# Attention with its eight banks shared out anew: three one-bank places for maxima, four banks for scores by key

### What is the reference?

```python
x = x + 0.5 * ffn(layernorm(x))      # x @ kernel + bias + low-rank additions
x = x + attn(layernorm(x))
x = x + 0.5 * ffn(layernorm(x))

def attn(x):                          # q, k, v: (2, 32 heads, 1024, 16)
    scores = einsum('bhqd,bhkd->bhqk', q, k) / sqrt(16)
    scores = where(causal, scores, -inf)
    out = einsum('bhqk,bhkd->bhqd', softmax(scores), v)
    return out.transpose(0, 2, 1, 3).reshape(2, 1024, 512) @ Wo.T + bo
```

### What does the change do?

Each of a job's two heads gets a place of its own, one bank wide, and a semaphore event of its own; there are three places in banks 0 to 2. Scores by key get four banks, 3 to 6. The pieces below the diagonal are cut anew so that every bank holds equal parts, which one reduction instruction takes: EDGE (four parts of 128 columns) and MID (two of 256) in place of LOW, MID and HIGH. The `top` tile has two more slots, which the maxima of EDGE fill. The number of matmul columns for maxima stays the same. A diagonal job, whose two heads are interleaved, waits for both of its places before it starts.

```diff
-LOW = [("one", e, ((0, 3, 0, 384), (0, 1, 0, 128))) for e in range(2)]
-MID = [("one", e, ((0, 2, 0, 256), (1, 2, CH, 256))) for e in range(2)]
+EDGE = [("one", e, tuple((c, q, c * CH + (q - 1) * P, P) for c in range(2) for q in (1, 3))) for e in range(2)]
+MID = [[("one", e, tuple((c, q, c * CH, 2 * P) for q in (2, 3))) for e in range(2)] for c in range(2)]
 FULL = [("one", e, ((1, q, 0, CH),)) for q in range(CT) for e in range(2)]
-HIGH = [("one", e, ((1, 3, CH, 384), (1, 1, CH, 128))) for e in range(2)]
 DIAGONAL = [[("diag", c, r) for r in range(PAIRS)] for c in range(2)]
 
 
-RING = [("turn", 1)] + LOW + MID + DIAGONAL[0] + FULL[0:2] + [("turn", 0)] + FULL[2:8] + HIGH + DIAGONAL[1]
-FIRST = LOW + MID + DIAGONAL[0] + FULL[0:2] + [("turn", 0)] + FULL[2:8] + HIGH + DIAGONAL[1]
+RING = [("turn", 1)] + EDGE + MID[0] + DIAGONAL[0] + FULL[0:2] + [("turn", 0)] + FULL[2:8] + MID[1] + DIAGONAL[1]
+FIRST = RING[1:]
...
+def place_count(jobs):
+    return sum(1 if job[0] == "turn" else 2 for job in jobs)
...
+RING_AT = [place_count(RING[:n]) for n in range(len(RING))]
+FIRST_AT = [place_count(FIRST[:n]) for n in range(len(FIRST))]
+NR, NF = place_count(RING), place_count(FIRST)
...
-EXP_BANKS = 3
-assert NE % EXP_BANKS == 1 and NPACK == EXP_BANKS and NS % PBUF == 0
+EXP_BANKS = 4
+assert NE % EXP_BANKS == 0 and NS % PBUF == 0
...
-        PLACES, EXP_BANK, O_BANK = 2, 4, 7
+        PLACES, EXP_BANK, O_BANK = 3, 3, 7
+        assert NPACK == PLACES
...
-        top = sb("top", [P, 5, HG * CT])
-        BELOW, DIAG_OF, BEFORE = (0, 3), (1, 2), 4
+        top = sb("top", [P, 7, HG * CT])
+        BELOW, DIAG_OF, EDGE_OF, BEFORE = (0, 5), (1, 4), (2, 3), 6
...
-            def maxima(job, place):
-                banks = ps[:, 2 * place:2 * place + 2, :]
+            def maxima(job, r, place):
+
+                bank = ps[:, place, :]
                 if job[0] == "diag":
-                    _, c, r = job
-                    dst = kinds(DIAG_OF[c], 1, 1)[:, :, r, 0, :]
-                    dve.tensor_reduce(dst, banks.rearrange("p e (q n) -> p e q n", n=P), AX.X,
-                                      ALU.max).then_inc(place_taken.sem, 1)
-                elif job in MID:
-                    _, e, parts = job
-                    dst = kinds(BELOW[0], BELOW[1] - BELOW[0], 2)[:, e, :, :, parts[0][1]]
-                    dve.tensor_reduce(dst, banks.rearrange("p r (c n) -> p r c n", c=2), AX.X,
-                                      ALU.max).then_inc(place_taken.sem, 1)
+                    _, c, pair = job
+                    dst, n = kinds(DIAG_OF[c], 1, 1)[:, r, pair, 0, :], CT
                 else:
                     _, e, parts = job
-                    at = 0
-                    for c, q, a, w in parts:
-                        kind = BEFORE if a == 0 and c == 1 else BELOW[c]
-                        last = dve.tensor_reduce(kinds(kind, 1, 1)[:, e, :, 0, q], banks[:, :, at:at + w], AX.X, ALU.max)
-                        at += w
-                    last.then_inc(place_taken.sem, 1)
+                    n = len(parts)
+                    if n == 4:
+                        dst = kinds(EDGE_OF[0], 1, 2)[:, e, r, :, 1::2]
+                    elif n == 2:
+                        dst = kinds(BELOW[parts[0][0]], 1, 1)[:, e, r, 0, 2:4]
+                    else:
+                        dst = kinds(BEFORE, 1, 1)[:, e, r, 0, parts[0][1]:parts[0][1] + 1]
+                src = bank.rearrange("p (c q n) -> p c q n", c=2, q=2) if n == 4 and job[0] == "one" else \
+                    bank.rearrange("p (q n) -> p q n", q=n)
+                dve.tensor_reduce(dst, src, AX.X, ALU.max).then_inc(place_taken.sem, 1)
...
+                maxima(job, 0, place)
+                dve.wait_ge(*place_made[n + 1])
+                maxima(job, 1, (place + 1) % PLACES)
+                for c in range(2):
+                    if job == JOIN_AT[c]:
+                        join(n + 1, c)
...
-            def top_scores(e, r, part, at, place, pack):
-
-                c, q, a, w = part
-                return pe.matmul(ps[:, 2 * place + r, at:at + w], q_pack[pack][rows_of(e, KROWS), c, r, q * P:(q + 1) * P],
-                                 k_pack[pack][rows_of(e, KROWS), r, a:a + w], start=True, stop=True)
+            def top_scores(e, r, parts, place, pack):
+
+                at = 0
+                for c, q, a, w in parts:
+                    mm = pe.matmul(ps[:, place, at:at + w], q_pack[pack][rows_of(e, KROWS), c, r, q * P:(q + 1) * P],
+                                   k_pack[pack][rows_of(e, KROWS), r, a:a + w], start=True, stop=True)
+                    at += w
+                mm.then_inc(place_made.sem, 1)
...
+                places = (place, (place + 1) % PLACES)
                 for half in range(2):
                     a = (0, HALF)[half]
                     for e in range(2):
-                        to = ps[:, 2 * place + e, :].rearrange("p (q n) -> p q n", q=CT)[:, :, a:P]
+                        to = ps[:, places[e], :].rearrange("p (q n) -> p q n", q=CT)[:, :, a:P]
                         above = hide[rows_of(e, HALF), ((0, 2), (1, 0))[half][e], a:P]
                         pe.matmul(to, pick[rows_of(e, HALF), (half + e) % 2, :],
                                   above.unsqueeze(1).to_broadcast([HALF, CT, P - a]), start=half == 0, stop=False)
                 for q in range(CT):
                     keys = slice(c * CH + q * P, c * CH + (q + 1) * P)
                     for e in range(2):
-                        mm = pe.matmul(ps[:, 2 * place + e, q * P:(q + 1) * P],
+                        mm = pe.matmul(ps[:, places[e], q * P:(q + 1) * P],
                                        q_pack[pack][rows_of(e, KROWS), c, r, q * P:(q + 1) * P],
                                        k_pack[pack][rows_of(e, KROWS), r, keys], start=False, stop=q == CT - 1)
-                mm.then_inc(place_made.sem, 1)
+                        if q == CT - 1:
+                            mm.then_inc(place_made.sem, 1)
...
-                    if EXPS[2 * k][1] == EXPS[2 * k + 1][1]:
+                    same = EXPS[2 * k][1] == EXPS[2 * k + 1][1]
+                    if same:
                         exp_scores(u, r, 2 * k, 0)
-                        place_free(ring_at(u, n))
-                        diagonal_scores(job[1], job[2], place, pack)
-                        exp_scores(u, r, 2 * k + 1, 0)
                     else:
                         both_banks(u, r, k)
-                        place_free(ring_at(u, n))
-                        diagonal_scores(job[1], job[2], place, pack)
+                    place_free(at)
+                    place_free(at + 1)
+                    diagonal_scores(job[1], job[2], place, pack)
+                    if same:
+                        exp_scores(u, r, 2 * k + 1, 0)
                     return
                 _, e, parts = job
                 assert EXPS[2 * k][1] == EXPS[2 * k + 1][1] == 1 - e
-                widths = [part[3] for part in parts]
-                place_free(ring_at(u, n))
-                top_scores(e, 0, parts[0], 0, place, pack)
-                exp_scores(u, r, 2 * k, 0)
-                if len(parts) == 2:
-                    top_scores(e, 0, parts[1], widths[0], place, pack)
-                mm = top_scores(e, 1, parts[0], 0, place, pack)
-                if len(parts) == 1:
-                    mm.then_inc(place_made.sem, 1)
-                exp_scores(u, r, 2 * k + 1, 0)
-                if len(parts) == 2:
-                    top_scores(e, 1, parts[1], widths[0], place, pack).then_inc(place_made.sem, 1)
+                for n in range(PAIRS):
+                    place_free(at + n)
+                    top_scores(e, n, parts, (place + n) % PLACES, pack)
+                    exp_scores(u, r, 2 * k + n, 0)
```

More of the change, by code:

```diff
@@ L775, in _ @@
                 chunk(i)
-LOW = [("one", e, ((0, 3, 0, 384), (0, 1, 0, 128))) for e in range(2)]
-MID = [("one", e, ((0, 2, 0, 256), (1, 2, CH, 256))) for e in range(2)]
+EDGE = [("one", e, tuple((c, q, c * CH + (q - 1) * P, P) for c in range(2) for q in (1, 3))) for e in range(2)]
+MID = [[("one", e, tuple((c, q, c * CH, 2 * P) for q in (2, 3))) for e in range(2)] for c in range(2)]
 FULL = [("one", e, ((1, q, 0, CH),)) for q in range(CT) for e in range(2)]
-HIGH = [("one", e, ((1, 3, CH, 384), (1, 1, CH, 128))) for e in range(2)]
 DIAGONAL = [[("diag", c, r) for r in range(PAIRS)] for c in range(2)]
-RING = [("turn", 1)] + LOW + MID + DIAGONAL[0] + FULL[0:2] + [("turn", 0)] + FULL[2:8] + HIGH + DIAGONAL[1]
-FIRST = LOW + MID + DIAGONAL[0] + FULL[0:2] + [("turn", 0)] + FULL[2:8] + HIGH + DIAGONAL[1]
+RING = [("turn", 1)] + EDGE + MID[0] + DIAGONAL[0] + FULL[0:2] + [("turn", 0)] + FULL[2:8] + MID[1] + DIAGONAL[1]
+FIRST = RING[1:]
 LAST = [("turn", 1)]
 JOIN_AT = {0: DIAGONAL[0][-1], 1: DIAGONAL[1][-1]}
-NR, NF = len(RING), len(FIRST)
-assert NR % 2 == 0 and NF % 2 == 1
+def place_count(jobs):
[3 more added lines that the diff above has]
```

(79 more changed lines are left out.)

### Where does the old version spend its time?

How to read it: one execution, slowest core, us unless ns; L and a number is a source line. 1 busy time by engine, 2 the same in 40 slices (tenths; PEclk the granted TensorE clock), 3 DMA queues, 4 the chain that set the end, 5 groups by cost and what they waited for, 6 DMA issues and landing times. The chain is left out here.

```text
span 867.6 us, 17665 instructions
## 1 busy us (share of the span) xinstructions
PE 791.5 (91%) x5392; PEld 499.8 (58%) x5392; DVE 592.5 (68%) x813; ACT 411.1 (47%) x823; POOL 229.7 (26%) x441
## 2 busy tenths in 40 slices
PE   6889999899878899999999999999999999699997
PEld 4767778687655554444444444444444442588886
DVE  4476655655528788888888888888888840656763
ACT  2222213122120477777777777777776774222120
POOL 4323223331200121122221222112211221436441
PEclk9999999999995699999999999999999995799999
DMA  9746163361497536754577545774457017447711
GB/s 287 226 111 196 60 167 139 110 169 63 104 274 91 67 46 85 102 77 68 69 88 100 70 66 64 99 96 66 65 72 101 16 63 158 94 113 152 179 62 48
DMA packets 81886, 92.91 MB, mean 107 GB/s; under 512 B 43148, under 2 KB 44684, under 8 KB 81852
## 3 DMA queue, kind: packets, MB, share of 16 engines
q1 hardware_dynamic: 81852, 92.50, 53.2%
HBM read 56.97 MB, written 34.87 MB: 106 GB/s over the span
## 5 line engine op out<-in xcount | busy, mean ns | idle before, releaser
L973 ACT ACTIVATE b_probs<-ps 128x512 f32<-128x512 f32 (+2 forms) x640 | 312.5, 558 | 156.6 <-PE ps L1103 151.4
L1025 DVE TENSOR_REDUCE b_top<-ps 128x2 f32<-128x1024 f32 (+2 forms) x256 | 232.5, 954 | 25.9 <-PE ps L1074 25.3
L958 POOL TENSOR_SCALAR_AFFINE_SELECT b_probs<-b_probs 128x256 f32<-128x256 f32 x256 | 101.1, 406 | 373.8 <-ACT b_probs L973 371.1
L1103 PE MATMUL ps<-b_q_pack,b_k_pack 50*128 50x512 f32 (+1 forms) x480 | 137.4, 401 | 0.2
L1074 PE MATMUL ps<-b_k_pack,b_q_pack 48*128 48x512 f32 (+3 forms) x400 | 100.2, 370 | 9.7 <-DVE b_top L1025 9.7
L1013 DVE TENSOR_REDUCE b_top<-ps 128x8 f32<-128x1024 f32 x64 | 77.1, 1223 | 39.6 <-PE ps L1089 39.6
L1119 PE MATMUL ps<-b_probs,b_v_pack 128*17 128x512 f32 (+1 forms) x960 | 101.4, 494 | 0.2
L1074 PEld LDWEIGHTS ps<-b_k_pack,b_q_pack 48*128 48x128 f32 x400 | 60.7, 191 | 64.4 <-DVE b_top L1025 45.9
L1103 PE MATMUL ps<-early_q_pack,early_k_pack 50*128 50x512 f32 (+3 forms) x288 | 86.6, 428 | 2.8 <-ACT b_probs L973 2.6
L1103 PEld LDWEIGHTS ps<-b_q_pack,b_k_pack 50*128 50x128 f32 x480 | 66.2, 185 | 39.2 <-ACT b_probs L973 37.8
L1074 PE MATMUL ps<-early_k_pack,early_q_pack 48*128 48x512 f32 (+3 forms) x240 | 64.0, 395 | 14.6 <-DVE b_top L1025 8.3
(11 more groups left out here) (126 smaller groups left out, 1210.7 us busy)
## 6 DMA issues: line engine op xcount, KB each, us to landing
q_scr<-a_parts SPq DMA_DIRECT2D x16, 512.0 KB, 4.1
k_scr<-a_parts SPq DMA_DIRECT2D x16, 512.0 KB, 2.8
b_q_pack<-q_scr SPq DMA_DIRECT2D x60, 128.0 KB, 5.5
b_k_pack<-k_scr SPq DMA_DIRECT2D x60, 128.0 KB, 6.0
early_q_pack<-q_scr SPq DMA_DIRECT2D x36, 128.0 KB, 5.5
early_k_pack<-k_scr SPq DMA_DIRECT2D x36, 128.0 KB, 5.8
v_scr<-a_v_tile SPq DMA_DIRECT2D x16, 272.0 KB, 5.4
a_x_in<-x SPq DMA_DIRECT2D x16, 256.0 KB, 2.8
```

Of the source, the lines that this page charges most:

```text
L958: pool.affine_select(out=diagonal, in_=diagonal, compare_op=ALU.is_ge, fill=0.0, base=0, pattern=[[0, PAIRS], [1, P]], channel_multiplier= ...
L973: act.activation(probs[:, s % PBUF, e, pairs[0]:pairs[-1] + 1, 0:w], ps[:, exp_bank(r, j), 0:len(pairs) * w].rearrange("p (r n) -> p r n", ...
L1025: last = dve.tensor_reduce(kinds(kind, 1, 1)[:, e, :, 0, q], banks[:, :, at:at + w], AX.X, ALU.max)
L1103: mm = pe.matmul(ps[:, exp_bank(r, j), n * w:(n + 1) * w], k_pack[r][rows_of(e, SROWS), pairs[n], kt * P:(kt + 1) * P], q_pack[r][rows_of( ...
```

### How fast was the old version?

| what | value |
|---|---|
| time, median of 3 runs (lowest, highest) | 875.79 us (875.07, 884.22) |
| profiled execution: its own time, its span | 869.31 us, 867.6 us |
| busy share of the span: PE, DVE, ACT, POOL | 91%, 68%, 47%, 26% |
| busy in the stretch 500 to 600 us, inside attention: PE, DVE, ACT | 94.48, 83.12, 73.98 us of 100 |
| granted TensorE clock, mean; in that stretch | 0.956; 1.00 |
| maxima, L1025 (LOW, FULL, HIGH): 256 instructions | 232.5 us busy, idle before them 25.9 us |
| maxima of diagonals, L1013: 64 instructions | 77.1 us busy, idle before them 39.6 us |
| exponentials, L973: 640 instructions | 312.5 us busy, idle before them 156.6 us |

### Faster or slower?

Slower: a run takes 4.0% more time than it did.

The changed kernel takes 923.26 us (median of four runs, 907.07 to 945.56) where the kernel before takes 875.43 (four runs). Two of its four runs, 936.80 and 945.56, lie over 1.5% above its fastest at a lower granted clock (0.902 and 0.895 against 0.944) and are left out of the ratio, which is 1.0401 with a 95% interval of 1.0338 to 1.0463: slower by 4%. The prediction was 877 us in a range of 863 to 893; the profiled execution took 909.73, with a span of 908.0 us against 867.6.

A forecast was written before the change was run, and what follows sets the result against it. No engine was full in attention; TensorE, VectorE and ScalarE held each other up through banks. Plus 0.5 us at diagonals and minus 0.5 after turned maxima, in all plus 0.1 a unit, 1 to 2 us, gave 877 us, 863 to 893.

The forecast's parts named there:

- 1 us a unit is 16 us of the end: Attention stage, sixteen units of one repeating 27.45 us period: each 1 us added to a unit adds 16 us overall.
- the sum of 0.1 us a unit: Attention unit: plus 0.5 us at the diagonals, minus 0.5 after turned maxima, whole rows nearly unchanged; 1 to 2 us overall.
- Two rounds stay near 2.7 us: Whole-row maxima, 2.66 us before: TensorE's fourth bank waits 1.11 us plus two signals, where scores by key waited 1.19.
- The diagonal pair and the turn: Second diagonal job waits for the previous one's first bank, plus 0.5 us a unit; job after turned maxima, minus 0.5.
- The strongest way to a slower end: VectorE's 0.9 us and 0.7 at the diagonals both lengthen the unit: 1.6 us, 901 us total; slower by over 1%: 0.32.
- VectorE's 0.9 us for its added instructions: Maxima in an attention unit: fourteen more VectorE instructions, each split costing 0.065 us, 0.9 us a unit.
- 0.7 us at the diagonals: Diagonal jobs of an attention unit: the loss assumed there in the 901 us case, 0.7 us a unit.
- the wait changes its owner: Two whole-row rounds: TensorE's wait passes from a bank ScalarE holds to one VectorE reads; rounds stay near 2.7 us.

### Why was the prediction wrong: the loop's code, and rounds that were not priced?

The prediction added up the waits of one unit, came to 0.1 us more in each of sixteen units, and so to 877 us with a range of 863 to 893; the changed kernel took 923.26 us, 907.07 at its fastest. The main cause has two parts of about equal size, 18 and 21 us. The first is TensorE's code. The changed kernel's loop over three units has 1,729 instructions of TensorE in a pass where the kernel before has 1,627, and they no longer stay loaded: the profile after has 36 packets of instructions instead of 17. At the two turns of the loop where they are fetched again TensorE pauses for 4.21 and 3.14 us, and the granted clock behind a pause is 0.50; at the third turn nothing is fetched and there is no pause. With TensorE's loop written out and nothing else changed, the slowdown falls from 4.0% to 1.9%, by some 18 us, of which units of 28.80 instead of 29.05 us are 4; the same edit leaves the kernel before where it was (870.34 us, ratio 0.9982). Put the other way round, 96 more TensorE instructions in the loop of the kernel before, with its banks untouched, bring pauses of 3.5 us at every turn and 919.03 us. The second part is the unit of attention itself, 28.80 us against 27.44 with both loops written out, which is 21.8 us in sixteen units. A table of where a unit's time lies, from VectorE's timelines at full clock:

| stretch of a unit, us | before | before, loop written out | after | after, loop written out | the same with four places, three banks |
|---|---|---|---|---|---|
| turned maxima to first diagonal job (pieces below the diagonal) | 6.32 | 6.28 | 6.76 | 6.84 | 6.72 |
| first diagonal job to whole rows | 2.54 | 2.54 | 3.13 | 3.20 | 2.64 |
| whole rows, across the other turn | 3.27 | 3.27 | 2.90 | 2.90 | 2.97 |
| six jobs of whole rows, last pieces, to the last diagonal pair | 10.98 | 10.99 | 11.64 | 11.34 | 10.76 |
| last diagonal pair to turned maxima | 4.36 | 4.36 | 4.52 | 4.52 | 4.67 |

Point by point:

- **The code of the loop was not in the sum at all.** The prediction counted fourteen more instructions for VectorE and none for TensorE, and took every unit to be alike. The first step that failed is "1 us a unit is 16 us of the end": units at two turns of the loop took 37.29 and 37.73 us, not 29.05. The second is the sum of 0.1 us a unit, which came to 1.36 with the loops written out and 1.57 in them. With TensorE's loop written out the changed kernel took 891.19 us, inside the range, but by luck: its unit is 1.36 us longer and not 0.1.
- **"Two rounds stay near 2.7 us" was the right mechanism with its price left out.** The prediction had the wait of two rounds of whole rows pass from ScalarE, which held a bank for scores by key, to VectorE, which holds a place, at the same length. As foretold, TensorE's fourth bank waits for the first to be read, and starts at 1.28 us where the scores by key had been held to 1.19. But 2.77 against 2.66 us is a loss, and over the six jobs of whole rows, the last pieces and the start of the diagonals it comes to 0.66 us a unit. With both loops written out two rounds last 2.70 us, as foretold, and 0.35 of the 0.66 is left. With four places the stretch goes to 10.76 us, below the kernel before: VectorE then reads sixteen banks in 10.04 us on end. That run also has three banks for scores by key; with three places, three such banks instead of four changed a unit by 0.05 us, so the gain is the places'.
- **The diagonal pair and the turn came out near what was predicted.** The second diagonal job, which now waits for the first bank of the one before, was to lose 0.5 us and lost 0.59 (2.54 to 3.13; 0.66 with both loops written out, the largest loss of the unit); with four places it is 2.64. The job after the turned maxima, which needs one freed bank only, was to gain 0.5 and gained 0.37.
- **The new cut of the pieces below the diagonal was overlooked.** The prediction said nothing of the eight more matmuls a unit. In each of the two EDGE rounds eight of 128 columns stand where four (two of 384, two of 128) stood, and the stretch to the first diagonal job grew by 0.44 us (0.56 with both loops written out). Four places leave 0.40 of it, so it is not the places; no run had the old cut with the new banks, so that it is these matmuls is read from the traces and not shown alone. Sixteen more small matmuls in the kernel before cost 0.66 us a unit, which fits.
- **The strongest way to a slower end had the right size, 1.6 us a unit, for half the wrong reason.** It was that VectorE's 0.9 us for its added instructions and 0.7 us at the diagonals both land on the path. The second did, at 0.59; the first did not. Cutting every reduction of the kernel before in two, with nothing else changed, gave 878.81 us and a unit of 27.65: VectorE's idle time took in all but 0.2 us.
- **The fourth bank for scores by key bought nothing**, as the words "the wait changes its owner" had it: with TensorE's loop written out and three places a unit is 28.80 us with four such banks and 28.85 with three.

The traces settle the sum. Fifteen units at 1.57 us (29.05 less the usual 27.48) are 23.6 us, the two turns of the loop 18.7, the other units at low clock some 3 net, and the first maxima 2.2; the last stage gave 6.9 back, at a granted clock of 0.95 against 0.89; why the clock stood higher there is not known. That is about the 40.4 us between the spans.

### What carries over to other kernels?

Count the instructions of each engine in a loop's body before and after a change, and look in the DMA queues for instruction packets in later passes: here 6% more waits and matmuls were enough for a body to be fetched again, and the price (over 37 us for a unit of 29) had nothing to do with the banks that the change was about. When PSUM is shared out anew, follow the engine that fills the banks around one period and write down which bank ends its wait; a bank given to one engine's queue was worth nothing here (0.05 us a unit), since the wait then ended on another engine. A wait that changes its owner still has a length: 0.11 us in two rounds stood for 0.66 us in a unit.

### What did the runs show of the hardware?

Fetching TensorE's instructions cost nothing that these runs can show in straight code, and several microseconds at the turn of a loop. With TensorE's loop written out, instructions came in throughout (33 packets against 17) and the kernel before took the same time (ratio 0.9982); where the loop's code was fetched again, TensorE stood still for 3.1 to 4.2 us at the turn, and at the one turn of the changed kernel where it was not, TensorE waited 0.68 us for VectorE, as at other turned maxima. The Trainium skill, page "Advanced Engine Details and Errata", section "ISA Cache", gives TensorE 128 KB for instructions in lines of 16 KB, 256 instructions each. The packets agree with the line (six of them are 0.10 MB). Of the size the trace says less: 1,729 instructions are 6.8 such lines of eight and did not stay at two turns of three, where 1,627 (6.4 lines) did; and a pass that fetched took in nine packets, more than the body's own lines. Why the limit lies between is open.

TensorE's clock fell to the 1.2 GHz level behind the pauses, and a unit that takes 29.05 us at full clock took 37.73 with a pause of 3.14: the low clock cost more than the pause. The Trainium skill, page "TensorE: Matmul & The Clock Gate", section "What's actually happening", says that the lower clock is the default and that activity lifts it, and the trace agrees at the pauses: behind the one of 3.14 us the granted clock is 0.50 in all of 600 to 617 us. It also fell in the kernel with four places, to 0.75 in 566 to 590 us, where TensorE had no stop over 0.7 us from 290 to 745 us. That kernel lost more than its shorter unit had gained (901.24 us with units of 27.76, 891.19 with units of 28.80). That part was not settled.
